# Attention and feed-forward tower on 8 cores: second transpose of maxima ahead of the first scores, ScalarE's copies behind the first maxima, the fourth tile out of its bank sooner, one copy more issued by Pool

## Chip, cores and metric

One Trainium2 chip, all 8 cores, each running the same program on its own share. The metric is the device time of one execution in microseconds, that of the slowest core.

## What is computed

Token ids (4 sequences of 512) pick rows of a table of 256 channels; then come a layer norm and an attention with 16 heads of 16 channels, added to the rows, and a layer norm and a gated feed-forward with a shift by one token, added again. Cut to what matters here:

```python
h = one_hot(x) @ e
n = layernorm(h)
q, k, v = n @ Wq.T, n @ Wk.T, n @ Wv.T          # 16 heads of 16 channels
attn = softmax(q @ k.T / sqrt(256), axis=-1)    # per head
h = h + attn @ v
y = layernorm(h)
prev = y shifted by one token
r = sigmoid((mu_r * y + (1 - mu_r) * prev) @ W_r.T)
kk = (mu_k * y + (1 - mu_k) * prev) @ W_k.T
out = h + r * (square(relu(kk)) @ W_v.T)
```

## The kernel before

Each core has 256 of a sequence's 512 tokens as queries (two tiles of 128) and all 512 as keys (four tiles). One more token, the one before its own first (the halo), is carried through in small pieces of its own.

Five semaphore-ordered engine programs are written out by hand; on each engine the order of the code is the order of the work.

- **Start.** Pool gathers the four tiles of rows by indirect DMA (L336), VectorE and ScalarE do the layer norm, TensorE transposes each tile into a bank (`transpose_norm`, L874), and ScalarE copies it out (`xT_out`, L470). TensorE keeps busy with filler matmuls (L859) until the first tile is there.
- **Projections.** They come in five units: Q0, K0A, K0B, K1, Q1 (Q or K, first or second half of the channels; K0 in two halves of the tokens). Each unit is cut into three bf16 parts, so that scores come out as exact as in f32. ScalarE casts the first part (`first_part`, L475) and copies the whole (`whole_out`, L480); VectorE subtracts for the second part (`second_part`, L646); Pool subtracts twice for the third: the whole minus the first part (q_rest or k_rest, L356 and L348), then the rest minus the second part (L362 and L351).
- **Stacking.** The scores of a head take one matmul over stacked parts of q and k. Each part of a unit is copied from SBUF to SBUF into the stacks `q_stack` and `k_stack` by one DMA (`fill`, L257), issued by SP, Pool or ScalarE. A `fill` adds 16 to a semaphore: `filled_max` (issued by SP) and `filled_max_other` (by Pool or ScalarE) for what the maxima need, `filled` and `filled_pool` for the rest.
- **Maxima.** For each of 32 pairs of a head and a query tile, TensorE computes the scores in one matmul (`scores_for_max`, L932) and VectorE reduces them to their negated maxima (L664), 685 ns each on average. The first two heads use masked copies of q (`masked_query`, L650; L920) so as not to wait for the stacks. Eight maxima (0 to 7) go ahead of all else (`AHEAD`); then two or three go with each step.
- **A row of maxima.** Four maxima make a group. They are split into two bf16 numbers, for group 0 by VectorE (`split_first`, L796 and L798), for the others by Pool (`split_max`, L368 and L370). TensorE transposes them (`shared("mT", G)`, L991), ScalarE copies the result (L498), and SP sends it as two more rows into `q_stack` (`fill_maxima`, L265), so that the scores come with the maximum subtracted.
- **Steps.** There are 16 steps of two heads: transposed scores (`scores_transposed`, L953), one exponential over both (ScalarE L578), the weighted sums (L973). Groups 0 and 1 are steps 0, 1 and 2, 3. Step 0 waits for the first row of maxima (`m_filled[0]`), step 2 for the second. A table of places, `SHARED_AT`, says where in TensorE's program the transposes of maxima stand: (-1, n) is behind maximum n - 1 of those ahead, (s, MIDDLE) and (s, END) are in step s.
- **End.** Layer norm, mixing, feed-forward, output.

What stands around the change: SP's queue is a list of `fill`s with waits between; ScalarE's program issues two `fill`s for the second half of the channels (part 0 of Q1 and of K1) behind `halo_q_heads` (L560); Pool's program issues `fill`s between its subtractions. TensorE's third score, the first that reads the stacks, waits for four `fill`s of SP and two of Pool:

```python
                    if n == max(GH * FIRST[c], MASKED):
                        pe.wait_ge(filled_max[c], 16 * 2 * (MAX_SLOTS - 1))
                        pe.wait_ge(filled_max_other[c], 16 * 2)
```

Of the kernel before, what the change touches and what calls it, by code (L numbers as in the profile page):

```python
# [29 lines left out]
GH = 4  # L30
# [22 lines left out]
MAX_SLOTS = 3  # L53
# [21 lines left out]
AHEAD = 8  # L75
# [10 lines left out]
MT_AT.update({0: (-1, GH + 2), 1: (0, MIDDLE)})  # L86
# [14 lines left out]
PLACES = ([(-1, n) for n in range(AHEAD + 1)]  # L101
# [4 lines left out]
def build(nc, ids, e, w, mu, consts_in, out):  # L106
    ctx = ExitStack()
    with ctx:
# [153 lines left out]
        def fill_maxima(engine, G):  # L262

            t, g = GROUP[G]
            engine.dma_start(q_stack[KS:KS + NM, g * GH:(g + 1) * GH, own(t)], mT[:, G, :]).then_inc(m_filled[G], 16)  # L265
# [3 lines left out]
        def _(sp):  # L269
# [14 lines left out]
            sp.wait_ge(part1_ready, Q0 + 1)  # L284
            fill(nc.sync, 0, False, 1, 2, filled_max[0])
# [19 lines left out]
            fill(nc.sync, 1, True, 0, 5, filled[1])  # L305
            fill(nc.sync, 1, False, 1, 3, filled[1])
# [4 lines left out]
            sp.wait_ge(taken["mT"], 2)  # L311
            fill_maxima(nc.sync, 1)
# [12 lines left out]
        def _(pool):  # L325
# [49 lines left out]
            without_first_part(Q0, 1)  # L375
            pool.wait_ge(part0_ready, K0B + 1)
            fill(nc.gpsimd, 0, True, 0, 2, filled_max_other[0])
            third_part(Q0, 1, q0_part2)
# [75 lines left out]
        def _(act):  # L454
# [89 lines left out]
            xT_out(2)  # L544
            first_part(Q0)
            xT_out(3)
# [12 lines left out]
            for c in range(NC):  # L559
                nc.scalar.activation(halo_q_heads[:, c, :], consts[:, MASK0:MASK0 + QUAD], ACT.Copy,  # L560
                                     scale=halo_q[:, NC - 1 - c:NC - c]).then_inc(halo_heads_ready, 1)
            fill(nc.scalar, 1, False, 0, 1, filled_max_other[1])
            fill(nc.scalar, 1, True, 0, 2, filled_max_other[1])
            shared("mT", 0)
            shared("halo_s", 0)
            v_out(0)
            v_out(1)
            for s in range(STEPS):
# [284 lines left out]
        def _(pe):  # L853
# [55 lines left out]
            def scores_for_max(n):  # L909
# [14 lines left out]
                for c in range(NC):  # L924
                    if n == max(GH * FIRST[c], MASKED):
                        pe.wait_ge(filled_max[c], 16 * 2 * (MAX_SLOTS - 1))
                        pe.wait_ge(filled_max_other[c], 16 * 2)
# [152 lines left out]
            def values_after(place):  # L1080
                for _ in range(VALUES_AFTER.get(place, 0)):
                    values(*next(of_values))

            for n in range(AHEAD):
                scores_for_max(n)
                for kind, i in SHARED_AT[-1, n + 1]:
                    shared(kind, i)
                values_after((-1, n + 1))
            for s in range(STEPS):
# [108 lines left out]
```

## Time and profile before

| | us |
|---|---|
| runs before (3) | 68.42, 70.86, 68.08; median 68.42 |
| profiled execution, its own time | 68.23 |
| its span on the slowest core (core 5) | 66.4 |
| spans of the eight cores | 65.7 to 66.4 |
| TensorE busy (share of the span) | 58.0 (87%) |
| VectorE busy | 45.9 (69%) |
| ScalarE busy | 36.3 (55%) |
| Pool busy | 30.2 (45%) |

The span runs from the first to the last instruction of a core; the 1.8 us between it and the execution's own time lie around the program. Times in the rows are microseconds from the start of the span on core 5. The granted clock of TensorE was 1.0 on seven cores and 0.996 on the eighth.

### The profile page before, as it was taken

The numbers are of one execution on the slowest core, as the hardware profiler recorded it, in microseconds if no ns is written. First come the engines' busy times: TensorE is split into PE (matmuls) and PEld (weight loads), VectorE is DVE, ScalarE is ACT, GpSimd is POOL, SyncE is SP. The second block draws the span as 40 slices with busy tenths as digits, with TensorE's granted clock in tenths as the row PEclk, the third lists the DMA queues.
The fourth block names the chain that finished last, engine by engine and source line by source line (L and its number), as shares of the span: only waits on it lengthen the run. The fifth ranks groups of instructions, "written<-read, shape, count | busy, mean of one in ns | idle before, by whom it ended". The sixth has DMA issues, their size and how long they took to land.

```text
span 66.4 us, 1803 instructions; the slowest of 8 cores (65.7 to 66.4 us)
## 1 busy us (share of the span) xinstructions
PE 58.0 (87%) x680; PEld 42.9 (65%) x680; DVE 45.9 (69%) x112; ACT 36.3 (55%) x80; POOL 30.2 (45%) x63
## 2 busy tenths in 40 slices
PE   0899928999999979989899999999989999978930
PEld 0899917899965165555466666666668957956820
DVE  3390499229996998598685787877955848947760
ACT  0160544476464044673586897967779767637400
POOL 5388675128989950202020184838687255030000
PEclk9999999999999999999999999999999999999999
DMA  0766652404799993554040051400000000000022
GB/s 0 161 135 121 116 152 41 142 6 116 172 124 221 209 123 63 135 143 120 15 128 31 10 164 15 144 6 0 11 0 1 10 0 0 0 0 0 0 80 78
DMA packets 5194, 4.96 MB, mean 75 GB/s; under 512 B 978, under 2 KB 4210, under 8 KB 5186
## 3 DMA queue, kind: packets, MB, share of 16 engines
q1 hardware_dynamic: 4578, 3.81, 25.8%
q0 software_dynamic: 320, 0.85, 6.3%
q10 hardware_dynamic: 288, 0.20, 2.5%
q8 instruction: 5, 0.08, 0.6%
q14 instruction: 3, 0.02, 0.1%
HBM read 2.18 MB, written 0.26 MB: 37 GB/s over the span
## 4 chain that ended last, share of the span: by engine, by line
PE 58%; issue 9%; SPq 8%; DVE 8%; ACT 5%; POOL 4%; DMA 3%; POOLq 1%; DVEq 0%
PE ps_mx L859 11%; PE ps_st L953 9%; SPq L257 7%; PE ps_pv L973 7%; PE ps_mx L932 6%; DVE neg_max L664 4%; PE ps_mx L884 3%; ACT probs L578 3%; PE ps_st L884 3%; DMA q_stack<-mT 3%; PE ps_bg L884 2%; PE ps_st L893 2%; PE ps_mx L920 2%; PE ps_bg L995 2%; PE ps_st L1048 2%
## 5 line engine op out<-in xcount | busy, mean ns | idle before, releaser
L664 DVE TENSOR_REDUCE neg_max<-ps_mx 128x1 f32<-128x512 f32 x32 | 20.6, 685 | 5.7 <-PE ps_mx L932 5.6
L578 ACT ACTIVATE probs<-ps_st 128x1024 f32<-128x1024 f32 x16 | 16.2, 1021 | 3.2 <-PE ps_st L953 2.7
L859 PE MATMUL ps_mx<-ident_b 128*128 128x128 bf16 x92 | 7.8, 264 | 3.1 <-POOL ident_b L330 1.9
L953 PE MATMUL ps_st<-q_stack,k_stack 98*128 98x128 bf16 x128 | 9.6, 219 | 0.3 <-DMA q_stack<-mT 0.3
L932 PE MATMUL ps_mx<-k_stack,q_stack 96*128 96x512 bf16 (+1 forms) x30 | 9.4, 382 | 0.2
L859 PEld LDWEIGHTS ps_mx<-ident_b 128*128 128x128 bf16 x92 | 7.4, 123 | 3.3 <-POOL ident_b L330 1.9
L953 PEld LDWEIGHTS ps_st<-q_stack,k_stack 98*128 98x128 bf16 x128 | 7.9, 99 | 2.2 <-issue 1.6
L368 POOL CAST m_part<-neg_max 128x4 bf16<-128x4 f32 x7 | 1.3, 187 | 14.5 <-DVE neg_max L664 14.5
L973 PE MATMUL ps_pv<-probs,v_aug 128*32 128x128 f32 x192 | 7.5, 278 | 0.1
L973 PEld LDWEIGHTS ps_pv<-probs,v_aug 128*32 128x32 f32 x192 | 4.6, 109 | 2.6 <-issue 2.0
L336 POOL DMA_INDIRECT h_all<-e,id_c x4 | 4.1, 1024 | 1.9 <-DVE id_c L621 1.1
L932 PEld LDWEIGHTS ps_mx<-k_stack,q_stack 96*128 96x128 bf16 (+1 forms) x30 | 2.6, 96 | 3.2 <-DVE neg_max L664 2.4
L498 ACT COPY mT<-ps_bg 8x128 bf16<-8x128 bf16 x7 | 1.8, 251 | 5.0 <-PE ps_bg L991 5.0
L412 POOL TENSOR_TENSOR rden<-sums,minus_one 128x4 f32<-128x4 f32 x4 | 4.1, 1020 | 0.7 <-ACT sums L501 0.7
L893 PE MATMUL ps_st<-wT,xnT 128*128 128x256 f32 x16 | 4.2, 392 | 0.0
L893 PEld LDWEIGHTS ps_st<-wT,xnT 128*128 128x128 f32 x16 | 2.9, 189 | 0.7 <-issue 0.2
L629 DVE BATCH_NORM_STATS2 stats<-h_all 128x6 f32<-128x256 f32 x4 | 1.7, 422 | 2.4 <-DMA h_all<-e,id_c 2.4
L650 DVE TENSOR_SCALAR q_masked<-q_part,consts 128x256 bf16<-128x256 bf16 x2 | 3.1, 1538 | 0.0
L343 POOL TENSOR_TENSOR rstd<-mean_var,half 128x1 f32<-128x1 f32 x4 | 2.4, 596 | 1.4 <-DVE mean_var L634 1.2
L459 ACT ACT_TABLE_LOAD x1 | 1.3, 1283 | 3.1 <-DVE known L623 3.1
L424 POOL TENSOR_TENSOR rstd<-mean_var,half 128x1 f32<-128x1 f32 x2 | 1.1, 562 | 3.8 <-DVE mean_var L751 3.8
L470 ACT COPY xnT<-ps_st 128x256 f32<-128x256 f32 x4 | 1.5, 377 | 2.3 <-PE ps_st L874 2.3
(156 smaller groups left out, 107.9 us busy)
## 6 DMA issues: line engine op xcount, KB each, us to landing
wT<-w SPq DMA_DIRECT2D x6, 256.0 KB, 3.1
k_stack<-k_part SPq DMA_DIRECT2D x9, 128.0 KB, 3.4
q_stack<-q_part SPq DMA_DIRECT2D x10, 64.0 KB, 2.4
k_stack<-k_part POOLq DMA_DIRECT2D x2, 128.0 KB, 3.7
k_stack<-k_part ACTq DMA_DIRECT2D x1, 128.0 KB, 5.6
q_stack<-mT SPq DMA_DIRECT2D x8, 2.0 KB
out<-y SPq DMA_DIRECT2D x1, 128.0 KB, 1.7
out<-y SPq DMA_DIRECT2D x2, 64.0 KB, 1.6
```

Source lines behind the costliest of these rows:

```text
L257: engine.dma_start(stack[first:first + (D - 1) * MAX_SLOTS + 1:MAX_SLOTS, c * NH:(c + 1) * NH, :], parts[:, c, part, :]).then_inc(signal, 16)
L336: nc.gpsimd.indirect_dma_start(h_all[:, t, :], None, e, bass.IndirectOffsetOnAxis(ap=id_c[:, t:t + 1], axis=0)).then_inc(gathered[t], 16)
L412: nc.gpsimd.tensor_tensor(rden[:, G, :], heads[:, :, D], minus_one[:], ALU.pow).then_inc(rden_pool, 1)
L578: nc.scalar.activation(probs[:, first:first + PAIR].rearrange("p h t q -> p (h t q)"), ps_st[s % 2][:].rearrange("p h t q -> p (h t q)"), ...
L650: nc.vector.tensor_scalar(q_masked[:, h], q_part[:, 0, 0:2, 0:P], consts[:, MASK0 + h:MASK0 + h + 1], None, ALU.mult).then_inc(masked_read ...
L664: nc.vector.tensor_reduce(neg_max[:, n:n + 1], ps_mx[n % 2][:], AX.X, ALU.max, negate=True).then_inc(mx_reduced, 1)
L859: mm(bank[:, 0:P], ident_b[:], ident_b[:], start=True, stop=True)
L884: last = mm(unit_bank[u][:, tile * P - t0:(tile + 1) * P - t0 + extra], wT[:, m, k, c * P:(c + 1) * P], xnT[:, k, tile * P:(tile + 1) * P ...
L893: last = mm(v_bank[t // 2][:, (t % 2) * C:(t % 2 + 1) * C], xnT[:, c, own(t)], wT[:, WV, c, :], start=(c == 0), stop=(c == NC - 1))
L932: mm(ps_mx[n % 2][:], q_stack[0:rows, head, own(t)], k_stack[0:rows, head, :], start=True, stop=True).then_inc(mx_ready, 1)
L953: last = mm(ps_st[s % 2][:, i, kt, :], k_stack[0:KS + NM, g * GH + h, own(kt)], q_stack[0:KS + NM, g * GH + h, own(t)], start=True, stop=True)
L973: last = mm(pv_bank[G][h * VW:(h + 1) * VW, :], v_aug[:, kt, g * GH + h, :], probs[:, (G % 2) * GH + h, kt, :], start=(kt == 0), stop=(kt ...
```

## The change

Four things are moved.

1. The second transpose of maxima leaves the middle of step 0 and stands behind the last of the maxima ahead, before step 0. Its copy on ScalarE moves ahead of the first exponential, and on SP its `fill_maxima` moves ahead of four `fill`s.
2. ScalarE issues its two `fill`s behind the copy of the first maxima, not ahead of it.
3. ScalarE copies the fourth tile out of its bank (`xT_out(3)`) ahead of Q0's first part.
4. The `fill` of Q0's second part goes from SP to Pool, as Pool's second of three in a row; Pool's first subtraction (`without_first_part(Q0, 1)`) moves behind the third. The waits of the third score are counted anew (3 and 3).

```diff
-MT_AT.update({0: (-1, GH + 2), 1: (0, MIDDLE)})
+MT_AT.update({0: (-1, GH + 2), 1: (-1, AHEAD + 1)})
...
-PLACES = ([(-1, n) for n in range(AHEAD + 1)]
+PLACES = ([(-1, n) for n in range(AHEAD + 2)]
...
             sp.wait_ge(part0_ready, Q0 + 1)
             fill(nc.sync, 0, False, 0, 0, filled_max[0])
-            sp.wait_ge(part1_ready, Q0 + 1)
-            fill(nc.sync, 0, False, 1, 2, filled_max[0])
             sp.wait_ge(part0_ready, K0B + 1)
...
             fill(nc.sync, 1, True, 0, 5, filled[1])
+            sp.wait_ge(taken["mT"], 2)
+            fill_maxima(nc.sync, 1)
             fill(nc.sync, 1, False, 1, 3, filled[1])
             fill(nc.sync, 1, False, 0, 4, filled[1])
             sp.wait_ge(part2_late, 2)
             fill(nc.sync, 1, False, 2, 5, filled[1])
             fill(nc.sync, 1, True, 2, 4, filled[1])
-            sp.wait_ge(taken["mT"], 2)
-            fill_maxima(nc.sync, 1)
...
             fill(nc.gpsimd, 0, False, 0, 1, filled_max_other[0])
-            without_first_part(Q0, 1)
+            pool.wait_ge(part1_ready, Q0 + 1)
+            fill(nc.gpsimd, 0, False, 1, 2, filled_max_other[0])
             pool.wait_ge(part0_ready, K0B + 1)
             fill(nc.gpsimd, 0, True, 0, 2, filled_max_other[0])
+            without_first_part(Q0, 1)
             third_part(Q0, 1, q0_part2)
...
             xT_out(2)
+            xT_out(3)
             first_part(Q0)
-            xT_out(3)
             first_part(K0A)
...
+            shared("mT", 0)
             fill(nc.scalar, 1, False, 0, 1, filled_max_other[1])
             fill(nc.scalar, 1, True, 0, 2, filled_max_other[1])
-            shared("mT", 0)
             shared("halo_s", 0)
             v_out(0)
             v_out(1)
+            shared("mT", 1)
             for s in range(STEPS):
...
-                        pe.wait_ge(filled_max[c], 16 * 2 * (MAX_SLOTS - 1))
-                        pe.wait_ge(filled_max_other[c], 16 * 2)
+                        pe.wait_ge(filled_max[c], 16 * (3 if c == 0 else 4))
+                        pe.wait_ge(filled_max_other[c], 16 * (3 if c == 0 else 2))
...
                 values_after((-1, n + 1))
+            for kind, i in SHARED_AT[-1, AHEAD + 1]:
+                shared(kind, i)
             for s in range(STEPS):
```

On TensorE, from the last two of the maxima ahead to maximum 10, before; `ps_bg<-ident_b,m_part` is the transpose of a row of maxima, `ps_st<-wT,xnT` the values, `ps_st<-q_stack,k_stack` the scores of step 0:

```order
L932 MATMUL ps_mx<-k_stack,q_stack 128x512 [waits mx_reduced] x2
L893 MATMUL ps_st<-wT,xnT 128x256 x2
L953 MATMUL ps_st<-q_stack,k_stack 128x128 [waits filled_pool,filled0,m_filled0,unit_out,ones_filled]
L953 MATMUL ps_st<-q_stack,k_stack 128x128 x7
L932 MATMUL ps_mx<-k_stack,q_stack 128x512 [waits filled_pool,filled0,mx_reduced]
L932 MATMUL ps_mx<-k_stack,q_stack 128x512 [waits mx_reduced]
L991 MATMUL ps_bg<-ident_b,m_part 8x128 [waits m_split,mT_taken]
L1005 MATMUL ps_pv<-ident,halo_p 128x64 [waits halo_s_taken]
```

The same stretch of TensorE's program after:

```order
L933 MATMUL ps_mx<-k_stack,q_stack 128x512 [waits mx_reduced] x2
L894 MATMUL ps_st<-wT,xnT 128x256 x2
L992 MATMUL ps_bg<-ident_b,m_part 8x128 [waits m_split,mT_taken]
L954 MATMUL ps_st<-q_stack,k_stack 128x128 [waits filled_pool,filled0,m_filled0,unit_out,ones_filled]
L954 MATMUL ps_st<-q_stack,k_stack 128x128 x7
L933 MATMUL ps_mx<-k_stack,q_stack 128x512 [waits filled_pool,filled0,mx_reduced]
L933 MATMUL ps_mx<-k_stack,q_stack 128x512 [waits mx_reduced]
L1006 MATMUL ps_pv<-ident,halo_p 128x64 [waits halo_s_taken]
```

The transpose, with its wait for the split of maxima 4 to 7, has moved from behind maxima 8 and 9 to ahead of step 0.

On Pool, from the first copy into the stacks to K1's first subtraction, before; a `DMA` row is the issue of a copy, the others are the subtractions:

```order
L257 DMA q_stack<-q_part 16x8x256 [waits part0_ready]
L356 TENSOR_TENSOR q_rest<-q_full,q_part 128x256 [waits unit_out]
L257 DMA k_stack<-k_part 16x8x512 [waits part0_ready]
L362 TENSOR_TENSOR q_part<-q_rest,q_part 128x256 [waits part1_ready,rest_ready]
L348 TENSOR_TENSOR k_rest<-k_full,k_part 128x512 [waits unit_out]
L351 TENSOR_TENSOR k_part<-k_rest,k_part 128x512 [waits part1_ready,k0_rest]
L257 DMA k_stack<-k_part 16x8x512 [waits k0_part2]
L356 TENSOR_TENSOR k_rest<-k_full,k_part 128x512 [waits unit_out]
```

The same stretch of Pool's program after:

```order
L257 DMA q_stack<-q_part 16x8x256 [waits part0_ready]
L257 DMA q_stack<-q_part 16x8x256 [waits part1_ready]
L257 DMA k_stack<-k_part 16x8x512 [waits part0_ready]
L354 TENSOR_TENSOR q_rest<-q_full,q_part 128x256 [waits unit_out]
L360 TENSOR_TENSOR q_part<-q_rest,q_part 128x256 [waits part1_ready,rest_ready]
L346 TENSOR_TENSOR k_rest<-k_full,k_part 128x512 [waits unit_out]
L349 TENSOR_TENSOR k_part<-k_rest,k_part 128x512 [waits part1_ready,k0_rest]
L257 DMA k_stack<-k_part 16x8x512 [waits k0_part2]
L354 TENSOR_TENSOR k_rest<-k_full,k_part 128x512 [waits unit_out]
```

Three copies now stand in a row, and all of Pool's subtractions stand behind them.

## Rows read from the trace of the kernel before

**Rows 1.** Chain that ended last, in order of time: start us, us, what.
```profile
29.96 1.87 DMA q_stack<-mT
...
31.88 0.62 PE ps_st L953 x8
...
44.53 0.43 PE ps_mx L932 x2
...
46.49 1.30 DVE neg_max L664 x2
...
48.47 0.22 PE ps_bg L991
```

**Rows 2.** Timeline of PE, 21 to 32 us: start, duration, what, idle before.
```profile
21.05 0.60 PE L932 MATMUL ps_mx<-k_stack,q_stack 48*128 48x512 bf16 x2
...
26.94 0.61 PE L953 MATMUL ps_st<-q_stack,k_stack 98*128 98x128 bf16 x8
...
27.91 0.22 PE L991 MATMUL ps_bg<-ident_b,m_part 128*8 128x128 bf16 x1
28.06 0.46 PE L1005 MATMUL ps_pv<-ident,halo_p 64*128 64x64 f32 x4
...
31.38 0.22 PE L991 MATMUL ps_bg<-ident_b,m_part 128*8 128x128 bf16 x1
31.88 0.62 PE L953 MATMUL ps_st<-q_stack,k_stack 98*128 98x128 bf16 x8 [0.28 <-DMA q_stack<-mT]
```

**Rows 3.** Timeline of DVE, 14 to 32 us.
```profile
16.28 2.27 DVE L650 TENSOR_SCALAR q_masked<-q_part,consts 128x256 bf16<-128x256 bf16 x1
...
23.00 0.57 DVE L798 TENSOR_TENSOR m_part<-neg_max,m_part 128x4 bf16<-128x4 f32 x1
...
25.78 1.29 DVE L664 TENSOR_REDUCE neg_max<-ps_mx 128x1 f32<-128x512 f32 x2 [0.24 <-PE ps_mx L932]
27.80 3.13 DVE L664 TENSOR_REDUCE neg_max<-ps_mx 128x1 f32<-128x512 f32 x5 [0.73 <-PE ps_mx L932]
```

**Rows 4.** Timeline of ACT, 13.6 to 30 us.
```profile
13.91 0.38 ACT L475 CAST q_part<-ps_bg 128x256 bf16<-128x256 f32 x1
14.18 0.39 ACT L470 COPY xnT<-ps_st 128x256 f32<-128x256 f32 x1
```

**Rows 5.** Instructions on ps_mx, 13 to 21 us: ns shortest/median/longest, first and last start.
```profile
L884 PE MATMUL ps_mx<-xnT,wT x12: 275/275/348, 13.7 to 15.1; 128*128 128x128 f32 x12
```

**Rows 6.** Timeline of POOL, 14 to 25 us.
```profile
14.59 0.63 POOL L257 DMA_DIRECT2D q_stack<-q_part  x1 [2.79 <-ACT q_part L475]
...
16.10 0.55 POOL L257 DMA_DIRECT2D k_stack<-k_part  x1 [0.17 <-issue]
16.66 0.69 POOL L362 TENSOR_TENSOR q_part<-q_rest,q_part 128x256 bf16<-128x256 f32 x1
17.29 1.17 POOL L348 TENSOR_TENSOR k_rest<-k_full,k_part 128x512 f32<-128x512 f32 x1
...
19.98 0.53 POOL L257 DMA_DIRECT2D k_stack<-k_part  x1 [0.30 <-POOL k_part L351]
20.52 1.17 POOL L356 TENSOR_TENSOR k_rest<-k_full,k_part 128x512 f32<-128x512 f32 x1
21.77 1.16 POOL L362 TENSOR_TENSOR k_part<-k_rest,k_part 128x512 bf16<-128x512 f32 x1
22.88 0.67 POOL L356 TENSOR_TENSOR q_rest<-q_full,q_part 128x256 f32<-128x256 f32 x1
```

**Rows 7.** Timeline of POOL, the third of its four gathers.
```profile
5.82 0.95 POOL L336 DMA_INDIRECT h_all<-e,id_c  x1 [0.27 <-issue]
```

**Rows 8.** DMA issues: count, size of one, median us from issue to landing.
```profile
k_stack<-k_part SPq DMA_DIRECT2D x9, 128.0 KB, 3.4
k_stack<-k_part POOLq DMA_DIRECT2D x2, 128.0 KB, 3.7
k_stack<-k_part ACTq DMA_DIRECT2D x1, 128.0 KB, 5.6
```

## Prediction

> **What bounds the kernel now.** Read first the chain of work that ended last, then the timelines of the engines it passes. The chain leaves DMA for good at 31.88 us, where the scores of step 2 (PE L953) start as the second row of maxima lands (the landing is the piece before it, from 29.96); from there TensorE heads it piece after piece up to 44.96 [rows 1]. So whatever moves the start of step 2 moves the end by as much, and nothing that changes before it matters otherwise. The price of that landing is small, though: TensorE's own row shows it idle for only 0.28 us before 31.88, because the third transpose of maxima, the instruction ahead, started at 31.38 and let the next matmul start about 0.15 later (as 27.91 to 28.06), at 31.53 [rows 2]. Without the landing, step 2 would start 0.35 sooner and no more. What ends last ahead of it is VectorE: five maxima back to back from 27.80 to 30.93, and the third transpose needs the fourth of them [rows 2, 3]. The first of the five stands behind the scores of step 0 (26.94), so the time is set by when step 0 starts.
>
> **The second transpose ahead of the first scores.** It now stands before step 0 on TensorE, and it needs maximum 7. Before, that maximum ended at 27.07 (25.78 and 1.29, two of them) [rows 3], after step 0 had started. From the end of a maximum through Pool's split to the transpose takes 48.47 - 47.79 = 0.68 (46.49 and 1.30) [rows 1]. Unchanged otherwise, the transpose would start at 27.75 and step 0 at 27.90: 0.96 late. Everything queued behind on TensorE (step 0, maxima 8 to 13, the halo's sums, the third transpose) and VectorE's five maxima behind those slide by the same; the 0.35 at step 2 comes back. This edit by itself is +0.61. Its mirror, the maxima's copy ahead of four others on SP, removes the landing from the chain and is that 0.35; what is late next is the third transpose. The four copies behind it are wanted two steps later. The second copy of maxima on ScalarE moves ahead of the first exponential and costs it nothing, since that exponential waits for step 0.
>
> **The fourth tile out of its bank sooner.** ScalarE's copies start 0.27 apart, so the tile leaves 0.27 sooner and Q0's first part 0.27 later; K0's stays [rows 4]. Of the twelve projections into ps_mx, the two behind a wait for a tile took 0.35, not 0.275 [rows 5]; one wait goes. With the restart beside it I take 0.10 off TensorE (bounds 0 and 0.15), which here runs without a gap to the third score at 21.05 [rows 2].
>
> **Pool issues one copy more.** This is where the sum is decided, by what VectorE pays for Pool's neighbourhood. Two rows show it. The masked query at 16.28 should be short, but took 2.27 us and ended at 18.55, 0.09 after Pool's subtraction (17.29 and 1.17) had ended; Pool's copy, third part and that subtraction followed each other almost without a gap. The first split's subtraction of four columns took 0.57, from 23.00 to 23.57, and ended 0.02 after Pool's q_rest (22.88 and 0.67) [rows 3, 6]. VectorE gets through only where Pool pauses. The pauses to hit are the 0.08 between a subtraction and the one that reads it (21.69 to 21.77), and the time ahead of a copy's issue: 0.30 at 19.98, and 0.27 between gathers [rows 6, 7].
>
> Pool after the change: first copy at 14.59 + 0.27 = 14.86 to 15.49; second, after a pause of 0.27, 15.76 to 16.33 (0.57, between the 0.53 and 0.63 of its rows); third 16.60 to 17.15; q_rest to 17.83; third part at 17.91, where it was at 16.66 before: 1.25 late. The order after that is as before, so K1's first subtraction runs from 21.77 to 22.94, its second from 23.02, and Q1's first from 24.13 to 24.80 [rows 6]. Copies issued back to back on Pool are not in the trace: with no pauses the lateness is 0.71, with pauses of 0.30 and a copy of 0.63 it is 1.37. I take 1.25, nearest to the gathers' 0.27.
>
> In those pauses the masked queries get through: the first at 15.49, the second at 16.33, not at 18.55. That hides nothing on the chain, as TensorE reaches them only at 18.3. The third score needs Pool's third copy: issued at 16.60 and 3.7 on its way, 20.3, against a need at 20.9 [rows 8]; so it starts at 20.95.
>
> The first split then asks at 23.00 - 0.10 = 22.90. Before, it met q_rest; now it meets the end of K1's first subtraction (22.94) and the 0.08 behind it, and ends at 22.96: 0.61 sooner. The margin is thin: a request after about 23.0, or Pool 0.1 sooner, and it waits for two subtractions that leave no pause between them.
>
> **The sum.** Maxima 4 to 7 follow the split on VectorE, so maximum 7 ends at 27.07 - 0.61 = 26.46. Transpose at 27.14, step 0 at 27.29: 0.35 later than 26.94. Step 0 needs the first row of maxima, which leaves sooner as well. Maximum 8 moves from 27.80 to 28.15, the third transpose from 31.38 to 31.73, step 2 to 31.88: what it was. Change 0.0 on the profiled execution's 68.23, which is 68.2; the median of the runs before lies 0.19 above it, and I give 68.3.
>
> **ScalarE's copies behind the first maxima.** Its two issues, about 0.6 each like Pool's, now stand behind the copy of maxima, ahead of the halo's exponential and the first values. Their cover: the halo's probabilities are read after step 0, and the second values' copy waits for TensorE anyway. The two copies must land before maximum 12, the last of VectorE's five, is scored, near 30 us; issued from 23.7 and at worst 5.6 on their way [rows 8], they land by 29.9. If they were 1 us slower this would cost 0.9. The first row of maxima may land sooner with the DMA engines emptier; step 0 no longer stands where that counts.
>
> The Trainium skill's page "DMA: Bandwidth & Descriptors" (section Issuing engines are not separate DMA queues) says that copies from every engine share the same 16 DMA engines, and that spreading issues saves sequencer time alone. By that rule moving Q0's copy to Pool brings no bytes sooner, where an issue path of its own would let the third score's copies land up to one copy's issue (0.6) sooner; that would be worth nothing while TensorE is late there itself. The rule speaks against rival 4, whose chance stands without it. The landings here (3.7 from Pool, 3.4 from SP for one size) [rows 8] bear the rule out as far as they go.
>
> **Rivals.**
> 1. Slower: the split asks a little too late, finds Pool in K1's second subtraction and waits through Q1's first, to 24.80, as the masked query did over two. It then ends at 24.82, 1.25 late; maximum 7 at 28.32, the transpose at 29.00, step 0 at 29.15, step 2 at 33.74: +1.86, 70.1. If only cores that are ahead of the slowest lose the race (spans 65.7 to 66.0 against 66.4), the end is 65.9 + 1.86, 1.4 above: 69.6. It decides from a request at about 23.0, 0.1 off. For it: the thin margin on eight cores. Against: nearly all of Pool's uncertainty lies on the late side. The Trainium skill's page "SBUF — State Buffer" (section Who interferes with whom) has the mechanism: a VectorE instruction with two inputs in SBUF and a GpSimd instruction that reads SBUF take turns, the second blocked until the first ends. The two rows above agree; for the four-column case the wait is 0.57 there.
> 2. No pause between Pool's copies. The first masked query then waits to about 17.4; K0's second part, which stood right ahead of the query at 16.28 and so ended near 16.3, ends near 17.8, and SP's copy of it, which the third score needs, leaves 1.4 later. With what that copy had in hand the third score comes about 1 us late, the split asks at 24.0 and ends with q_rest at 23.55 + 0.71 = 24.26, 0.69 late. Step 0 at 28.59, step 2 at 33.18: +1.3, 69.5. Against: each copy on Pool has a pause ahead [rows 6, 7].
> 3. The split costs what it costs, wherever Pool is: only the 0.10 is gained. +0.61 - 0.10, 68.7.
> 4. Faster. If step 0 were held before by the first row of maxima as well and maximum 7 came sooner than worked out (a split that meets no Pool work, copies that land sooner), the most that adds up is 0.6 off: 67.6. More than that I find no row for.
>
> **How the numbers follow.** Forecast 0.40 (67.9 to 68.7 by itself), rival 1 0.26 (of it 0.12 at 70.1), rival 2 0.12, rival 3 0.12, rival 4 0.10. The range 67.6 to 70.1 takes in all the bounds above and leaves out the tails of the ends. A change of 2%, 1.4 us, is about what a measurement of this kernel tells from none: beyond it on the slow side (69.8) lie rival 1 at 70.1 and, for their own spread, 0.10 of those at 69.5 and 69.6: 0.22. On the fast side I leave 0.07 of rival 4 for a gain that the rows don't show. Within lie 0.71.
>
> **What would show it.** Right: the split's subtraction takes under 0.2 us and ends with K1's first subtraction; a pause of about 0.27 ahead of Pool's second and third copies; the masked queries end near 15.6 and 16.4; the second transpose near 27.1, followed at once by step 0; no DMA wait ahead of step 2, which starts within 0.3 of 31.88. Wrong: the split at over 1 us (rival 1), masked queries that end after 17.3 (rival 2), a split of about 0.57 (rival 3), or step 2 before 31.3, which would mean that VectorE's maxima were not what held it.

## The result and the profile after

The changed kernel takes 70.58 us (median of 4 runs, 69.77 to 70.94), the kernel before in the same series 68.66 (4 runs, 68.08 to 70.86). The ratio is 1.0225, with a 95% interval from 1.015 to 1.03: slower, and past the upper end of the predicted range. The profiled execution took 70.43 us on a span of 68.6. (Ratios leave out slow runs, in which one die's cores were over 1% longer at a lower clock or the time was over 1.5% above the kernel's fastest; where too few were left, none is given, and the medians in the table below are of all runs.)

The cores of the profiled execution: span and mean granted clock of TensorE.

```profile
core 0: 67.3 us, clock 0.994
...
core 3: 67.1 us, clock 1.000
...
core 5: 68.6 us, clock 0.973
core 6: 68.3 us, clock 1.000
```

Two things are to be told apart here: every core is longer (67.1 and more, 65.7 to 66.4 before), and core 5, the slowest, is longer still, at a lower clock. Core 5 copies the first tile out of its bank at 10.07 here and at 10.74 before, so 0.67 is to be added to its times up to the split before they are held against the prediction's.

Timeline of POOL on core 5, the stretch of [rows 6].

```profile
14.20 1.17 POOL L257 DMA_DIRECT2D q_stack<-q_part  x2 [2.12 <-ACT k_part L475]
15.37 0.53 POOL L257 DMA_DIRECT2D k_stack<-k_part  x1
15.91 0.69 POOL L354 TENSOR_TENSOR q_rest<-q_full,q_part 128x256 f32<-128x256 f32 x1
16.68 0.67 POOL L360 TENSOR_TENSOR q_part<-q_rest,q_part 128x256 bf16<-128x256 f32 x1
...
19.99 0.53 POOL L257 DMA_DIRECT2D k_stack<-k_part  x1 [0.30 <-POOL k_part L349]
...
21.78 1.15 POOL L360 TENSOR_TENSOR k_part<-k_rest,k_part 128x512 bf16<-128x512 f32 x1
22.89 0.67 POOL L354 TENSOR_TENSOR q_rest<-q_full,q_part 128x256 f32<-128x256 f32 x1
```

The three copies follow each other with no pause at all: 14.20 + 1.17 is 15.37, and 15.37 + 0.53 is 15.90. The two pauses of 0.27 that the prediction put between them don't exist; the 0.30 is there only where the issue waits for the subtraction ahead of it.

Timeline of DVE on core 5, as [rows 3].

```profile
14.61 0.28 DVE L651 TENSOR_SCALAR q_masked<-q_part,consts 128x256 bf16<-128x256 bf16 x1
...
15.42 1.28 DVE L651 TENSOR_SCALAR q_masked<-q_part,consts 128x256 bf16<-128x256 bf16 x1
...
22.36 0.59 DVE L797 CAST m_part<-neg_max 128x4 bf16<-128x4 f32 x1
22.99 0.58 DVE L799 TENSOR_TENSOR m_part<-neg_max,m_part 128x4 bf16<-128x4 f32 x1
```

The masked queries did get through early: they end at 14.89 and 16.70, which is 15.56 and 17.37 on the prediction's scale, against 16.02 and 18.55 before. The split did not: its cast of four columns takes 0.59 and ends at 22.95, with K1's second subtraction (21.78 + 1.15 = 22.93); its subtraction then waits for q_rest, Q1's first subtraction, and ends at 23.57, with that one's end at 23.56. On the prediction's scale that is 24.24, where the kernel before had 23.57. Both halves are late now; before it was one [rows 3], as the cast ahead of it took 0.17:

```profile
22.79 0.17 DVE L796 CAST m_part<-neg_max 128x4 bf16<-128x4 f32 x1
```

Timeline of PE on core 5, as [rows 2], and one line of core 6.

```profile
20.63 0.59 PE L933 MATMUL ps_mx<-k_stack,q_stack 48*128 48x512 bf16 x2 [0.28 <-DMA k_stack<-k_part]
...
23.72 0.22 PE L992 MATMUL ps_bg<-ident_b,m_part 128*8 128x128 bf16 x1 [0.95 <-DVE m_part L799]
23.87 2.89 PE L894 MATMUL ps_st<-wT,xnT 128*128 128x256 f32 x6
...
29.30 0.22 PE L992 MATMUL ps_bg<-ident_b,m_part 128*8 128x128 bf16 x1 [0.64 <-POOL m_part L368]
29.54 0.61 PE L954 MATMUL ps_st<-q_stack,k_stack 98*128 98x128 bf16 x8
...
33.98 0.22 PE L992 MATMUL ps_bg<-ident_b,m_part 128*8 128x128 bf16 x1
34.13 0.62 PE L954 MATMUL ps_st<-q_stack,k_stack 98*128 98x128 bf16 x8
```

```profile
35.88 0.59 PE L933 MATMUL ps_mx<-k_stack,q_stack 96*128 96x512 bf16 x2 [0.44 <-DMA k_stack<-k_part]
```

Read from the top: the third score waits for a copy (0.28); TensorE idles 0.95 for the split; step 0 stands behind the second transpose, which waits for Pool; step 2 follows the third transpose 0.15 behind with no wait for a DMA, as the change meant; and on core 6, in step 3, TensorE waits for a copy of k that was in nobody's way before.

Windows of core 5: busy time of each engine, then TensorE's granted clock.

```profile
24.00:25.00 1.00, 1.00 (x3) 0.82 (x4) 0.97 (x4) 0.23 (x1) 0.30 (x1) 0.50 0.00 0
25.00:26.00 1.00, 1.00 (x4) 0.82 (x3) 0.55 (x1) 0.72 (x3) 0.00 (x0) 0.50 0.37 89
26.00:27.00 1.00, 1.00 (x3) 0.17 (x3) 0.00 (x0) 0.53 (x2) 0.00 (x0) 0.50 0.79 214
```

Right behind the idle 0.95, core 5 ran at the lower of the clock's two levels (0.50, 1.2 GHz). From the first transpose to maximum 6 it took 3.62 us (23.72 to 27.34) where core 0 took 2.07 (23.63 to 25.70): 1.55 of core 5's time is that.

The cores start up to 0.8 us apart, so the kernels are compared from the moment when ScalarE copies the first tile out of its bank, each on a core whose clock held. The last columns take all timed runs: the median span of the cores whose mean clock was above 0.985, and how many core spans were below.

| kernel (core) | third max. starts | split ends | max. 7 ends | step 0 | step 2 | median span | at lower clock |
|---|---|---|---|---|---|---|---|
| before (0) | 10.73 | 12.84 | 16.34 | 16.51 | 21.23 | 65.8 | 16 of 600 |
| changed (0) | 10.92 | 13.52 | 17.02 | 17.93 | 22.52 | 67.4 | 7 of 32 |
| 1 second_alone (1) | 10.73 | 12.82 | 16.33 | 17.27 | 21.86 | 66.65 | 4 of 56 |
| 2 pool_copy_alone (2) | 10.73 | 13.57 | 17.07 | 16.89 | 21.93 | 66.5 | 8 of 32 |
| 3 fourth_tile_alone (5) | 10.80 | 12.87 | 16.37 | 16.19 | 21.19 | 66.0 | 4 of 96 |
| 4 scalar_copies_alone (5) | 10.73 | 12.82 | 16.32 | 16.13 | 21.12 | 65.95 | 2 of 80 |
| 5 changed_without_pool_copy (1) | 10.85 | 12.89 | 16.39 | 17.30 | 21.89 | 66.8 | 7 of 40 |
| 6 changed_without_second (1) | 10.83 | 13.55 | 17.05 | 16.87 | 21.86 | 66.45 | 6 of 32 |
| 7 changed_without_fourth_tile (2) | 10.73 | 13.57 | 17.06 | 17.98 | 22.57 | 67.25 | 8 of 32 |
| 8 before_pool_waits (3) | 10.73 | 12.42 | 15.92 | 16.62 | 21.21 | 65.8 | 7 of 96 |
| 9 changed_pool_waits (5) | 10.79 | 12.48 | 15.98 | 17.11 | 21.70 | 66.7 | 9 of 32 |
| 10 pool_waits_scalar_copies (5) | 10.73 | 12.42 | 15.92 | 15.73 | 20.73 | 65.5 | 9 of 96 |
| 11 pool_waits_scalar_copies_row (5) | 10.73 | 12.42 | 15.92 | 15.73 | 20.33 | 65.0 | 3 of 104 |
| 12 row_alone (3) | 10.74 | 12.84 | 16.34 | 16.20 | 20.79 | 67.05 | 32 of 48 |
| 13 changed_row_behind_two (1) | 10.79 | 13.50 | 17.00 | 17.92 | 22.50 | 67.15 | 6 of 32 |
| 14 before_row_behind_two (3) | 10.74 | 12.83 | 16.33 | 16.14 | 20.74 | 65.55 | 8 of 80 |

On core 0 the loss up to step 2 is 22.52 - 21.23 = 1.29: the split 0.68, the way from maximum 7 to step 0 another 0.74 (0.91 against 0.17), less 0.13 that step 2 gets back. What follows step 2 is another 0.29 longer on this core, in step 3: from step 2 to the last exponential cores 0, 1, 6 and 7 take 22.2 to 22.5, the other four 21.9 as before. Over all runs a core without a clock loss is 1.6 longer: 67.4 against 65.8.

### The profile page after: what moved, and what is told of

Read it like the earlier page. It is cut to its first block, busy times and chain, and to the rows that moved or that the text cites. A ratio compares the mean times of both kernels' runs of the same rounds, so it can differ in the third digit from the quotient of the medians.

```text
span 68.6 us, 1803 instructions; the slowest of 8 cores (67.1 to 68.6 us)
## 1 busy us (share of the span) xinstructions
PE 60.0 (87%) x680; PEld 43.8 (64%) x680; DVE 45.0 (66%) x112; ACT 36.5 (53%) x80; POOL 30.7 (45%) x64
## 4 chain that ended last, share of the span: by engine, by line
PE 44%; DMA 15%; DVE 15%; issue 8%; ACT 7%; POOL 5%; POOLq 1%; SPq 1%; DVEq 0%; ACTq 0%
PE ps_st L954 10%; DVE neg_max L665 8%; PE ps_mx L933 8%; DMA k_stack<-k_part 7%; PE ps_pv L974 7%; DMA h_all<-e,id_c 6%; PE ps_st L894 4%; ACT probs L579 3%; DMA id_i<-ids 2%; PE ps_bg L885 2%; PE ps_bg L996 2%; PE ps_bg L992 2%; PE ps_st L875 2%; PE ps_st L1049 2%; ACT xnT L470 1%
## 5 line engine op out<-in xcount | busy, mean ns | idle before, releaser
L894 PE MATMUL ps_st<-wT,xnT 128*128 128x256 f32 x16 | 5.5, 489 | 0.0
L894 PEld LDWEIGHTS ps_st<-wT,xnT 128*128 128x128 f32 x16 | 3.6, 240 | 1.5 <-issue 0.7
L992 PE MATMUL ps_bg<-ident_b,m_part 128*8 128x128 bf16 x8 | 1.7, 218 | 1.8 <-DVE m_part L799 0.9
L992 PEld LDWEIGHTS ps_bg<-ident_b,m_part 128*8 128x8 bf16 x8 | 0.7, 84 | 3.4 <-issue 3.4
```

The lines of the kernel that those rows point to most:

```text
L894: last = mm(v_bank[t // 2][:, (t % 2) * C:(t % 2 + 1) * C], xnT[:, c, own(t)], wT[:, WV, c, :], start=(c == 0), stop=(c == NC - 1))
L992: last = nc.tensor.transpose(ps_bg[0:NM * GH, 0:P // 2].bitcast(BF16), m_part[:, i].rearrange("p a n -> p (a n)"), ident_b[:])
```

## The experiments: one part alone

**1. The second transpose alone** (kernel before, all of part 1 of the change, nothing else):

```diff
-MT_AT.update({0: (-1, GH + 2), 1: (0, MIDDLE)})
+MT_AT.update({0: (-1, GH + 2), 1: (-1, AHEAD + 1)})
```

> The kernel before with the second transpose of maxima ahead of step 0 alone (its copy on ScalarE and its row on SP go with it). Theory (two costs that add: the order of the transpose, and the first split that waits for Pool): the split keeps its 0.57 us and ends as far behind the first maxima as before, maximum 7 ends where it did, step 0 starts about 0.9 us after it instead of 0.17, and step 2 comes 0.6 us later than before, with no DMA wait ahead of it: +0.6 us, about 69.0. Rival (the order is free, all of the loss is Pool's copy and the split): within 0.2 us of before. A second rival (the order is all of it): +1.3 us or more.

Measured 69.46 us (7 runs), ratio 1.0106 (1.0056 to 1.0157). PE on core 1, then one line of core 2:

```profile
26.90 0.22 PE L992 MATMUL ps_bg<-ident_b,m_part 128*8 128x128 bf16 x1 [0.70 <-POOL m_part L370]
27.17 0.61 PE L954 MATMUL ps_st<-q_stack,k_stack 98*128 98x128 bf16 x8
...
31.61 0.22 PE L992 MATMUL ps_bg<-ident_b,m_part 128*8 128x128 bf16 x1
31.76 0.62 PE L954 MATMUL ps_st<-q_stack,k_stack 98*128 98x128 bf16 x8
```

```profile
34.79 0.59 PE L933 MATMUL ps_mx<-k_stack,q_stack 96*128 96x512 bf16 x2 [0.52 <-DMA k_stack<-k_part]
```

The split stays where it was, step 0 waits for Pool's split of maxima 4 to 7, and step 2 is 0.63 later than on core 0 of before (21.86 against 21.23) and 0.72 later than on its core 5 (21.14): about the +0.61 of the prediction. The second line is new: on four cores TensorE waits in step 3 for a copy that now stands behind the row in SP's queue.

**2. Pool's copy alone** (kernel before, all of part 4):

```diff
+            pool.wait_ge(part1_ready, Q0 + 1)
+            fill(nc.gpsimd, 0, False, 1, 2, filled_max_other[0])
             pool.wait_ge(part0_ready, K0B + 1)
             fill(nc.gpsimd, 0, True, 0, 2, filled_max_other[0])
+            without_first_part(Q0, 1)
```

> The kernel before with only Q0's second copy moved from SP to Pool. Theory: Pool's subtractions come 0.65 us later (no pause between its copies), so the split's cast and subtraction wait through K1's second and Q1's first subtraction and end 0.65 us later relative to the first maxima; the third score waits for K0's copy by SP for some 0.2 to 0.3 us; step 0 and step 2 come 0.5 to 0.7 us later, +0.6 us. Rival (Pool's lateness is off the path; the loss in the changed kernel is the order alone): the split ends where it did, no change within 0.2 us.

Measured 69.46 us (4 runs), ratio 1.0146 (1.0079 to 1.0213). DVE on core 2:

```profile
22.14 0.90 DVE L796 CAST m_part<-neg_max 128x4 bf16<-128x4 f32 x1
23.08 0.58 DVE L798 TENSOR_TENSOR m_part<-neg_max,m_part 128x4 bf16<-128x4 f32 x1
```

The split asked at the old time and ended 0.7 later. The cast alone took 0.90, to the end of K1's second subtraction; with Pool out of the way it takes 0.17 (experiment 8). The third maximum starts where it did (10.73), not later, as was expected. Step 0 moves by less, 0.38 on this core against core 0 of before, as it had been waiting for its row there; step 2 moves by the whole 0.70.

**3. The fourth tile alone.**

```diff
-            first_part(Q0)
             xT_out(3)
+            first_part(Q0)
```

> The kernel before with only the fourth tile's copy ahead of Q0's first part. In the changed kernel's trace the cores whose fourth gather came late (4, 6, 7) cast Q0 0.5 us later behind the first tile than the others. Theory: on a core whose fourth tile is early the first scores come 0.1 us sooner, on a core where it is late Q0's cast waits for it and the first scores come 0.3 to 0.6 us later than without the edit; the slowest core decides, so 0 to +0.4 us over the runs. Rival (what the prediction took): 0.1 us sooner on every core, -0.1 us.

Measured 68.76 us (12 runs), ratio 1.0074 (1.0025 to 1.0122). The first maximum comes 0.10 sooner (8.37 after the first tile, 8.47 before), but the third score does not follow: TensorE stands idle ahead of it, and on cores 0 and 5 the third maximum starts 0.23 and 0.07 later. Step 2 is where it was on core 5 and 0.2 later on cores 0 and 4.

**4. ScalarE's copies alone.**

```diff
+            shared("mT", 0)
             fill(nc.scalar, 1, False, 0, 1, filled_max_other[1])
             fill(nc.scalar, 1, True, 0, 2, filled_max_other[1])
-            shared("mT", 0)
```

> The kernel before with only ScalarE's two copies behind the copy of the first maxima. In three traces the first row of maxima lands 0.1 to 0.15 us after ScalarE's second copy has, and step 0 starts 0.14 after that. Theory: the row of maxima lands by 26.2 instead of 26.5 to 26.8 (about 2 us after its issue, not 2.5), step 0 starts behind the values, 0.2 to 0.3 sooner, and step 2 up to 0.2 sooner, held by its own row of maxima: 0 to -0.3 us. Rival (the row is as slow for itself): no change at step 0.

Measured 68.6 us (10 runs), ratio 1.0022 (0.9967 to 1.0077): no difference. Step 0 starts 0.19 ahead of maximum 7's end on every core (0.17 behind it on core 0 before, 0.13 ahead on core 5), so the first row did land late before; but step 2 still waits 0.32 for the second row (core 5), and so the end doesn't move.

## The experiments: one part taken back

**5. The change without Pool's copy** (part 4 undone: Q0's second copy on SP again, Pool's subtraction ahead of its next copy).

> The changed kernel with the copy of Q0's second part back on SP, so that Pool's subtractions are not moved. Theory (Pool's third copy and the subtractions behind it make the first split ask 0.65 us late): the split ends about as before, 12.9 us after the first tile's copy on ScalarE, not 13.5; step 0 still 0.9 behind the end of maximum 7; step 2 about 21.9 behind that copy where the changed kernel has 22.5; quiet cores 66.5, time near 69.4. Rival (the parts only cost together, and the order on TensorE is what counts): quiet cores stay at 67.2, time near 70.3.

Measured 69.76 us (5 runs), ratio 1.0197 (1.0112 to 1.0281). The split is back at 12.89 and step 2 at 21.89, and the median span is 0.6 shorter than the changed kernel's (66.8, where 66.5 was expected). The ratio to the kernel before hardly is (1.0197 against 1.0225): 7 of 40 core spans had the lower clock, and waits in step 3 (0.76 on core 7) remain.

**6. The change without the second transpose** (part 1 undone).

> The changed kernel with the second transpose of maxima, its copy and its row back in their old places. Theory: the split stays 0.65 late (13.5 after the first tile's copy), but step 0 starts right behind it, 0.2 ahead of the end of maximum 7, as the halo of its row's landing is gone with ScalarE's copies moved; step 2 is held by the second row's landing, about 22.0 behind the first tile's copy; quiet cores 66.5, time near 69.3. Rival (the late split alone carries the loss, the order costs nothing behind it): quiet cores 67.2, time near 70.3.

Measured 69.85 us (4 runs), ratio 1.0154 (1.0065 to 1.0243). Step 0 starts 0.18 ahead of maximum 7's end though the split is late, step 2 waits for its row again (0.32 on core 3), and the median span is 0.95 shorter: 0.66 from the order (step 2 at 21.86, not 22.52), and the rest behind step 2.

**7. The change without the fourth tile** (part 3 undone).

> The changed kernel with the fourth tile copied out behind Q0's first part again. Theory (the fourth tile's place moves the first maximum 0.10 sooner and the third score, through the landing of K0's last copy, 0.2 later): the third maximum starts 10.75 us behind the first tile's copy, not 10.95, and step 2 comes at most 0.2 sooner; time 70.2 to 70.6. Rival (the earlier tile gives its 0.10 to the path): 70.7.

Measured 71.5 us (4 runs, 70.34 to 74.45), well over the expected time, with core spans at clocks down to 0.906; what can be read is the undisturbed cores. PE and DVE on core 2:

```profile
20.27 0.60 PE L933 MATMUL ps_mx<-k_stack,q_stack 48*128 48x512 bf16 x2
...
23.67 0.22 PE L992 MATMUL ps_bg<-ident_b,m_part 128*8 128x128 bf16 x1 [1.25 <-DVE m_part L799]
```

```profile
22.01 0.89 DVE L797 CAST m_part<-neg_max 128x4 bf16<-128x4 f32 x1
22.94 0.58 DVE L799 TENSOR_TENSOR m_part<-neg_max,m_part 128x4 bf16<-128x4 f32 x1
```

The third score is 0.19 sooner and waits for nothing, and the split ends where it ended (13.57 against 13.52): VectorE only waits longer for Pool. So the late third score cost the changed kernel nothing here, and the split's end is Pool's to set.

## The experiments: the mechanisms

**8 and 9. Pool kept out of the split**, in the kernel before and in the changed one. Pool waits for VectorE's split before it starts K1's subtractions:

```diff
             fill(nc.gpsimd, 0, True, 2, 4, filled_pool)
+            pool.wait_ge(m_split, 1)
             without_first_part(K1, 2)
```

> The kernel before with the same wait: Pool's subtractions of K1 and Q1 behind the first split. Theory: the subtraction of 0.57 us falls under 0.25, maxima 4 to 7, both rows of maxima and step 0 come 0.35 to 0.45 us sooner and all behind them with it: 68.2 if the kernel before has 68.66. Rival: no change, or slower because the third parts of K1 and Q1 come too late for SP's last copies (Pool done near 26.7 instead of 24.3 us, wanted near 28.7).

> The changed kernel with one wait more: Pool's subtractions of K1 and Q1 wait until the first split is done. Theory (VectorE's split is held by Pool's subtractions): the split's cast takes 0.17 us and its subtraction under 0.25 us although nothing of VectorE's own has changed, it ends about 1 us sooner than in the changed kernel, step 0 and step 2 come 0.9 to 1.0 us sooner, 1 us less than the changed kernel: 69.3. Rival (the split is slow for itself, or waits for something else): cast and subtraction stay at 0.59 and 0.58 us, no gain.

Before with the wait: 68.65 us (12 runs), ratio 1.0037 (0.9993 to 1.0082). DVE and PE on core 0:

```profile
22.08 0.17 DVE L797 CAST m_part<-neg_max 128x4 bf16<-128x4 f32 x1
22.29 0.16 DVE L799 TENSOR_TENSOR m_part<-neg_max,m_part 128x4 bf16<-128x4 f32 x1
```

```profile
26.85 0.61 PE L954 MATMUL ps_st<-q_stack,k_stack 98*128 98x128 bf16 x8 [0.93 <-DMA q_stack<-mT]
```

The split falls from 0.57 to 0.16 and maximum 7 ends 0.42 sooner, and none of it reaches the end: step 0 now waits 0.93 for its row of maxima. The row was issued at 23.13 and landed at 26.71, 0.13 behind the second of ScalarE's copies (26.58).

The changed kernel with the wait: 71.91 us (4 runs, 69.34 to 73.85), two of them with core spans at a clock of 0.90 to 0.93. On cores without that, split and maximum 7 come 1.04 sooner than in the changed kernel, step 0 and step 2 0.82 (Pool's subtractions now end later, and its split of maxima 4 to 7 with them: 26.86 for the transpose, 0.89 behind maximum 7), and the median span is 0.7 shorter. Pool's place beside the split is shown as the cause of that much. In the profiled execution the clock of cores 1 and 7 fell behind the 0.92 that TensorE now idles ahead of the second transpose, and core 7 ran at 0.50 from 30 to 42 us (span 72.0): the idle stretch that the order leaves can cost the clock too.

**10. Pool waits and ScalarE's copies behind** (8 and 4 together), and **11. the row as well**, ahead of SP's last two copies:

```diff
             fill(nc.sync, 1, False, 0, 4, filled[1])
+            sp.wait_ge(taken["mT"], 2)
+            fill_maxima(nc.sync, 1)
             sp.wait_ge(part2_late, 2)
```

> The kernel before with Pool's subtractions behind the first split and ScalarE's copies behind the copy of the first maxima. Pool's wait alone freed the split but step 0 then stood 0.9 us for its row of maxima, which landed 0.13 behind ScalarE's second copy. Theory: with those copies out of the way the row lands 2 us after its issue, step 0 comes 0.6 to 0.9 us sooner than in the kernel before, the third transpose with it, and step 2 is held by its own row of maxima, 0.4 to 0.5 sooner: -0.5 us, 68.0. Rival (the row's landing has nothing to do with ScalarE's copies): step 0 where it was, no gain.

> As pool_waits_scalar_copies, with SP's second row of maxima ahead of its last two copies. Theory: step 2 no longer stands for that row, it follows the third transpose 0.15 us behind and comes 0.7 to 0.9 us sooner than in the kernel before, unless the last two copies, 0.65 us later, hold the seventeenth maximum in step 3: -0.6 to -0.9 us, 67.7. Rival (the last copies land too late, as in second_alone where they took until 34.1): the gain of step 2 is given back in step 3, -0.3 us.

With two gates open (10) step 0 comes 0.78 sooner than before and step 2 0.5, but waits 0.33 for the second row: 68.44 us (12 runs), ratio 1.0019 (0.9978 to 1.0061); of the 0.3 on the median span nothing is left in the time, as 9 of 96 core spans had the lower clock. With all three open (11) step 2 follows its transpose: PE on core 5,

```profile
30.29 0.22 PE L992 MATMUL ps_bg<-ident_b,m_part 128*8 128x128 bf16 x1
30.44 0.62 PE L954 MATMUL ps_st<-q_stack,k_stack 98*128 98x128 bf16 x8
```

67.96 us (13 runs), ratio 0.9931 (0.9894 to 0.9969): the one version that beats both kernels, though two of its eight profiled cores wait for a copy in step 3 (0.22 and 0.33).

**12. The second row alone**, in the kernel before. The edit puts it ahead of four copies, as the change does, not ahead of two as the expectation has it:

```diff
             fill(nc.sync, 1, True, 0, 5, filled[1])
+            sp.wait_ge(taken["mT"], 2)
+            fill_maxima(nc.sync, 1)
             fill(nc.sync, 1, False, 1, 3, filled[1])
```

> The kernel before with one edit: SP sends the second row of maxima ahead of its last two copies. Theory (the row's landing was worth what TensorE idles before step 2, 0.28 on core 5, if the row lands ahead of the third transpose): step 2 follows that transpose 0.15 behind with no wait for a DMA; quiet cores 65.5 to 65.7, time 68.1 to 68.3, unless the two copies behind the row then land too late for step 3, which would give the gain back. Rival (step 2 is held by VectorE's maxima alone): no difference, 68.5.

Measured 71.99 us (6 runs), ratio 1.0529 (1.0434 to 1.0624): the times of both theories miss by far; the place is the one that the first names as its exception. PE on core 0, then the windows of that core (the number behind the five engines' busy times is the granted clock):

```profile
31.00 0.22 PE L991 MATMUL ps_bg<-ident_b,m_part 128*8 128x128 bf16 x1
31.15 0.62 PE L953 MATMUL ps_st<-q_stack,k_stack 98*128 98x128 bf16 x8
...
35.57 0.99 PE L932 MATMUL ps_mx<-k_stack,q_stack 96*128 96x512 bf16 x2 [2.19 <-DMA k_stack<-k_part]
```

```profile
34.00:36.00 2.00, 0.43 (x2) 0.13 (x2) 0.00 (x0) 0.44 (x1) 0.00 (x0) 0.91 0.44 121
36.00:38.00 2.00, 2.00 (x34) 1.41 (x33) 1.29 (x2) 0.00 (x0) 0.00 (x0) 0.50 0.04 14
38.00:40.00 2.00, 2.00 (x31) 1.25 (x27) 0.42 (x1) 1.05 (x3) 0.00 (x0) 0.74 0.01 4
```

Step 2 does come without a wait. But SP now stands at the row's wait with four copies behind it, and sends the last at 30.96, 21.0 behind the first tile (18.6 before, on core 5); it is 4.5 on its way (2.4 there) and lands at 35.4, and TensorE waits 0.57 to 2.19 us for it on all eight cores. On four of them (waits of 0.93, 1.02, 1.59 and 2.19) the clock falls to 0.50 behind the wait; on the other four (0.57, 0.86, 1.43, 1.62) it holds.

**13 and 14. The row behind two of the four copies**, in the changed kernel and in the one before (the diff of 11).

> The changed kernel with the second row of maxima on SP behind the first two of the four copies it was put ahead of. Theory (the two extra copies behind the row land too late for the last maxima of step 3): the wait for k_stack<-k_part in step 3 is gone on every core, step 2 still follows the third transpose 0.15 behind; step 2 to the last exponential is 21.9 on all cores; quiet cores 67.1 to 67.2, not 67.4; time near 70.2. Rival (the row needs its early place and step 2 waits for its landing again): step 2 0.3 behind the transpose or more, time 70.6.

> The kernel before with one edit: SP sends the second row of maxima ahead of its last two copies (not four, as in row_alone). Theory (the landing was worth the 0.28 to 0.35 that TensorE idles before step 2, and only the two extra copies behind the row undid it): step 2 follows the third transpose 0.15 behind on every core, no wait in step 3, quiet cores 65.5, time 68.1. Rival (any copy behind the row's wait lands too late): step 3 waits for k_stack<-k_part, time over 69.

No core of either profile waits in step 3 any more but core 7 of the kernel before (0.17, just behind a copy that landed at 33.02), and step 2 follows its transpose 0.15 behind on all 16. The changed kernel: 70.63 us (4 runs, 69.35 to 70.94), its median span 67.15, 0.25 less; from step 2 to the last exponential all cores take 21.9, where the changed kernel's core 0 took 22.2. The time is unchanged, where 70.2 was expected, as the slowest core had the lower clock in three of the four runs. The kernel before: 68.45 (10 runs), ratio 1.0024 (0.9972 to 1.0076), median span 65.55, 0.25 less, again lost in the time to 8 of 80 core spans at the lower clock. Where the clock fell in those is not seen: the profiled execution had none.

## Why the prediction was wrong

**The step that failed: a pause of 0.27 ahead of Pool's second and third copies.** It was taken from the gathers [rows 7], and the case without pauses was kept as a bound. The copies stand back to back. Pool's subtractions come 0.65 to 0.7 late, not 1.25, so the split, which asks at 22.36 on core 5 (23.03 on the prediction's scale), meets K1's second subtraction and then Q1's first, not the end of K1's first. In place of -0.61 it is +0.68. That term decided the sum: with +0.68 in its place and the +0.61 of the order it gives the 1.29 that core 0 shows up to step 2, or 69.5 where 68.2 stood. That it agrees so closely is luck: against core 5 of before, step 2 is 1.38 later. And 69.5 still lies within the range; what took the time past it are the two terms further down, step 3 and the clock.

**The cast was left out.** The prediction spoke of the split's subtraction alone; the cast ahead of it waits for Pool too (0.59 and 0.90 against 0.17). The Trainium skill's page "SBUF — State Buffer" (section Who interferes with whom) says that casts, as well as instructions with two inputs in SBUF, can need the port that VectorE shares with GpSimd. Both rows of experiment 2 agree.

**The second transpose alone, +0.61: right, a little small.** Experiment 1 gives +0.63 against core 0 of before and +0.72 against core 5, on which the prediction worked. Against core 5 the halves are near the forecast: step 0 comes 1.07 later (0.96 forecast; the transpose is 0.68 behind maximum 7, as worked out, but step 0 stands 0.26 behind it, not 0.15), and 0.35 comes back at step 2. On core 0, where step 0 had been waiting for its row, they are 0.76 and 0.13.

**"The four copies behind it are wanted two steps later": wrong.** The edit that moves the row ahead of them was costed at nothing. They are wanted in step 3, and too little room was left: 0.25 of the changed kernel's median span (13), and 0.26 to 0.52 on single cores in 1. Alone in the kernel before, the same edit cost 5% (12). Which cores wait goes by how long the last copy is on its way: 3.95 to 4.25 us on cores 0, 1, 6 and 7 of the changed kernel, which wait, 2.42 to 2.43 on cores 2, 3 and 5, and 3.39 on core 4. On the first four and on core 4 the trace has a 16 KB transfer of the queue that loads instructions inside that time (on core 6 from 32.46 to 34.38, the copy from 31.49 to 35.74), on the quick three only in its last 0.3. That this transfer holds the copy up was not tested.

**The fourth tile, -0.10: right for the first maximum, wrong for the third score.** The prediction had TensorE free to go on to it sooner; it waits for a copy of K0 instead (0.28 on core 5) and comes 0.19 later. Behind a split that ends with Pool this costs nothing (7); alone it made the kernel slower, not 0.10 faster (3). Why that copy lands later in the changed kernel, where SP issues it sooner, stays open.

**ScalarE's copies, 0: right for the time.** What they hid was missed, though: the first row of maxima lands behind them, and step 0 waited for it (0.20 on core 0 before, 0.93 in 8). The prediction had this only as something that may be and as rival 4's condition.

**The rivals.** The two slower ones were each right in half. Rival 2 had Pool's lateness (0.71) and the split's end (24.26, and 24.24 on core 5 by its scale), but not the way there: the first masked query ended at 15.56, only the second near its 17.4 (17.37); K0's second copy did not leave 1.4 later; and the third score came 0.2 late, not 1. Rival 1 had the wait: the cast finds Pool in K1's second subtraction, and the subtraction waits through Q1's first. Its time was wrong, as Pool is 0.68 late and not 1.25. Rival 3 fell with experiment 8 (0.16 without Pool). Rival 4's condition held on three of the eight cores before, where step 0 waited 0.20 to 0.34 for its row, but maximum 7 came later, not sooner.

**What no part of the prediction had: the clock.** A core is 1.6 longer; the time went up by 1.9 to 2.2. The rest is that more core spans hold a stretch at 1.2 GHz: 7 of 32 against 16 of 600, and the slowest of eight cores sets the time. In the one run of the changed kernel in which no core fell, the time was 69.77. TensorE idled 0.75 to 1.12 us ahead of the first transpose on the eight profiled cores, where it was 0.52 on core 5 before; one of the eight lost its clock there. That this idle stretch is what costs the other runs their clock is not shown: with it cut to 0.10 (9), 9 of 32 core spans still had the lower clock.

The rule cited from the Trainium skill's page "DMA: Bandwidth & Descriptors" (section Issuing engines are not separate DMA queues), that a copy on another engine's queue brings its bytes no sooner, agrees with the DMA issues in the profile after:

```profile
k_stack<-k_part SPq DMA_DIRECT2D x9, 128.0 KB, 4.0
...
k_stack<-k_part POOLq DMA_DIRECT2D x2, 128.0 KB, 4.4
```

Both take longer than before [rows 8]. On core 0 the copy that was moved lands 7.50 behind the first tile's start out of its bank (7.02 before), and the third score's last copy 10.42 (10.23 before).

## What to carry to other kernels

Before work on one engine is moved, take its start from the rows of the same instruction in the same situation (a copy whose wait is already met), and follow the new time to every small instruction of another engine that shares a port with it. A copy put ahead of others in a queue brings its own wait along: ask when the last one behind it is wanted, in steps and in microseconds. Where several waits end within half a microsecond of each other, removing one or two shows nothing (4, 8, 10 and 14 each move the time by nothing that can be measured), and all three together give 0.7%.

## What the runs showed of the hardware

- Copies issued by Pool with their waits met follow each other without a pause (1.17 us for two), where indirect gathers stand 0.27 apart.
- A cast of four columns on VectorE took up to 0.90 us beside Pool's subtractions, and 0.17 without them.
- TensorE's clock can fall to 1.2 GHz behind an idle stretch of about 1 us (0.93 and 1.02 in 12, 0.95 in the changed kernel) and need not behind one of 1.62: which cores lose it differs from run to run, and one such stretch cost core 5 of the changed kernel 1.55 us.
- A row of maxima of 2 KB issued at 23.13 landed 0.13 behind a copy that another engine had issued (26.58), 3.6 us on its way.
- Where the fourth tile's gather lands late, the first maximum follows the start of that tile's statistics by 7.4 us in both kernels (11.55 to 18.94 on core 1 before, 11.62 to 19.01 on core 6 after): a part of the spread between cores that the change doesn't touch.
